# Attention on one core: values multiplied per quad of heads, scores from 32 rows per head

### What does this kernel compute?

```python
# x (4, 512, 128), ctx (4, 77, 96)
q = layernorm(x) @ Wq.T + bq                    # 16 heads x 8
k, v = split(ctx @ Wkv.T + bkv)                 # per head 8 + 8
att = softmax(einsum('blhd,bmhd->blmh', q, k) / sqrt(8), axis=2)
x = x + einsum('blmh,bmhd->blhd', att, v).reshape(b, l, d) @ Wo.T + bo
h = layernorm(x)
probs, chosen = top-2 of softmax over experts(h @ gate_w.T)
x = x + sum over the chosen e: probs * ((silu(h @ wg[e].T) * (h @ wu[e].T)) @ wd[e].T)
```

### What does the change do?

Step V is made once for a quad, behind the scores of every second pair, and issues its four products together, each in its own column group of the array. Step S passes 32 partitions of keys and queries to each product in place of all 128. The waits count quads accordingly.

```diff
-            if n:
-                steps.append(("V", (n - 1) // PAIRS, (n - 1) % PAIRS))
+            if n and n % 2 == 0:
+                steps.append(("V", (n - 2) // PAIRS, (n - 2) % PAIRS // 2))
...
                     for g in range(2 * (n % 2), 2 * (n % 2) + 2):
-                        last = nc.tensor.matmul(st[0:M, g, :], ks[:, i, b, g, :], qs[b % 2][:, i, :], start=True, stop=True)
+                        r = slice(32 * g, 32 * g + 32)
+                        last = nc.tensor.matmul(st[0:M, g, :], ks[r, i, b, g, :], qs[b % 2][r, i, :], start=True, stop=True)
                     last.then_inc(s_s, 1)
                 elif kind == "V":
-                    n = PAIRS * b + s[2]
-                    i = s[2] // 2
+                    i = s[2]
+                    n = QD * b + i
                     pe.wait_ge(s_vp, 1)
-                    if s[2] % (PAIRS // 2) == 0 and n:
-                        pe.wait_ge(s_osb, n // (PAIRS // 2))
-                    pe.wait_ge(s_e, n + 1)
-                    for g in range(2 * (n % 2), 2 * (n % 2) + 2):
+                    if i % 2 == 0 and n:
+                        pe.wait_ge(s_osb, n // 2)
+                    pe.wait_ge(s_e, 2 * n + 2)
+                    for g in range(G):
                         last = nc.tensor.matmul(opv[32 * g:32 * g + 32, :], vp[:, b, i // 2, i % 2, g, :],
-                                                ex[:, n % ER, g % 2, :], start=(i % 2 == 0), stop=(i % 2 == 1),
+                                                ex[:, (2 * n + g // 2) % ER, g % 2, :], start=(i % 2 == 0), stop=(i % 2 == 1),
                                                 tile_position=(0, 32 * g))
                     last.then_inc(s_pv, 1)
...
                     if n >= ER:
-                        act.wait_ge(s_pv, n - ER + 1)
+                        act.wait_ge(s_pv, (n - ER) // 2 + 1)
...
-                elif kind == "V" and s[2] % (PAIRS // 2) == PAIRS // 2 - 1:
-                    hf = s[2] // (PAIRS // 2)
-                    act.wait_ge(s_pv, PAIRS * b + s[2] + 1)
+                elif kind == "V" and s[2] % 2 == 1:
+                    hf = s[2] // 2
+                    act.wait_ge(s_pv, QD * b + s[2] + 1)
```

### What does the profiler show before the change?

How to read it: one execution, slowest core, us unless ns; L and a number is a source line. 1 busy time by engine, 2 the same in 40 slices (tenths; PEclk the granted TensorE clock), 3 DMA queues, 4 the chain that set the end, 5 groups by cost and what they waited for, 6 DMA issues and landing times.

```text
span 327.0 us, 5548 instructions
## 1 busy us (share of the span) xinstructions
PE 254.9 (78%) x1353; PEld 179.6 (55%) x1354; DVE 151.4 (46%) x551; ACT 133.2 (41%) x229; POOL 102.8 (31%) x113
## 2 busy tenths in 40 slices
PE   6074799778888987997980359999999999999800
PEld 6033564334434433333870327888888888888700
DVE  6046906625544844245359003445554454555316
ACT  1047056657435444373114013544445554444300
POOL 3103102445010542551555700323333332333320
PEclk9667559979968999589696576999999999999975
DMA  1549300023100010100101210111111111111038
GB/s 45 156 143 398 91 10 0 0 78 126 64 8 1 26 49 0 36 33 0 43 25 33 91 34 18 41 36 48 49 48 43 41 42 37 49 49 41 15 122 265
DMA packets 20070, 19.87 MB, mean 61 GB/s; under 512 B 2978, under 2 KB 16615, under 8 KB 20054
## 3 DMA queue, kind: packets, MB, share of 16 engines
q1 hardware_dynamic: 17206, 15.17, 15.5%
q0 software_dynamic: 2272, 4.24, 3.9%
q10 hardware_dynamic: 576, 0.27, 0.3%
HBM read 13.13 MB, written 6.73 MB: 61 GB/s over the span
## 4 chain that ended last, share of the span: by engine, by line
PE 62%; DVE 16%; DMA 7%; issue 6%; POOL 3%; SPq 3%; ACT 1%; POOLq 0%; DVEq 0%; ACTq 0%
PE work L605 10%; PE opv L514 9%; PE st L584 6%; PE st L586 6%; PE st L585 6%; DVE nmx L794 4%; PE st L504 4%; DMA osb<-stack_dram 3%; PE opv L593 3%; PE work L593 2%; SPq L293 2%; PE work L522 2%; POOL xg L414 2%; DMA yr<-xb,ridx 2%; PE work L489 2%
## 5 line engine op out<-in xcount | busy, mean ns | idle before, releaser
L438 POOL DMA_INDIRECT yr<-xb,ridx x39 | 38.2, 978 | 87.6 <-DVE xb L908 87.6
L414 POOL DMA_INDIRECT xg<-xs,row x32 | 35.2, 1099 | 40.5 <-DVE row L872 32.1
L605 PE MATMUL work<-wd_s,xnT 128*128 x312 | 41.4, 276 | 1.0 <-DVE xb L908 1.0
L682 ACT ACTIVATE ex<-st 77x1024 f32<-77x1024 f32 x32 | 32.6, 1019 | 22.0 <-PE st L504 21.7
L718 ACT ACTIVATE qt<-st 128x512 f32<-128x512 f32 x39 | 23.3, 599 | 42.3 <-PE st L586 42.3
L897 DVE TENSOR_TENSOR qs_odd<-work,qs_odd 128x128 fp32r<-128x128 f32 x39 | 11.4, 291 | 61.2 <-ACT qs_odd L722 61.2
L605 PEld LDWEIGHTS work<-wd_s,xnT 128*128 128x128 f32 x312 | 37.9, 192 | 1.4 <-issue 1.4
L514 PE MATMUL opv<-ex,vp 77*32 77x512 f32 x128 | 38.2, 678 | 0.2
L584 PE MATMUL st<-split,qs_odd 128*128 x78 | 35.8, 459 | 1.5 <-DVE qs_odd L897 1.5
L794 DVE TENSOR_REDUCE nmx<-work 128x4 f32<-128x308 f32 x64 | 26.6, 472 | 20.7 <-PE work L489 20.6
L586 PE MATMUL st<-split,qs_odd 128*128 x78 | 31.9, 410 | 0.0
(11 more groups left out here) (140 smaller groups left out, 395.9 us busy)
## 6 DMA issues: line engine op xcount, KB each, us to landing
wgu_s<-wgu_dram SPq DMA_DIRECT2D x8, 512.0 KB, 3.6
xb<-xg SPq DMA_DIRECT2D x39, 65.0 KB, 1.9
wd_s<-wd_dram SPq DMA_DIRECT2D x8, 256.0 KB, 7.0
xs<-yr SPq DMA_DIRECT2D x4, 512.0 KB, 5.5
xb<-x_dram SPq DMA_DIRECT2D x4, 256.0 KB, 8.1
out_dram<-x SPq DMA_DIRECT2D x4, 256.0 KB, 2.5
yr<-xb,ridx POOLq DMA_INDIRECT x39, 2.2
osb<-stack_dram SPq DMA_DIRECT2D x1, 512.0 KB, 9.4
```

The lines of the kernel that those rows point to most:

```text
L414: pool.indirect_dma_start(out=xg, out_offset=bass.IndirectOffsetOnAxis(ap=row[:, t, k:k + 1], axis=0), in_=xs[:, t, k, :], in_offset=None) ...
L438: pool.indirect_dma_start(out=yr, out_offset=bass.IndirectOffsetOnAxis(ap=ridx[:, c % 2:c % 2 + 1], axis=0), in_=ysb[:, c % 2, :], in_offs ...
L605: last = nc.tensor.matmul(work[1][:, 0:D], hT[:, c % 2, P * n:P * n + P], wd_s[:, bass.ds(down_e, 1), D * n:D * n + D].rearrange("p a n -> ...
L682: nc.scalar.activation(ex[:, n % ER], st[0:M, 2 * (n % 2):2 * (n % 2) + 2, :], ACT.Exp, scale=SCALE).then_inc(s_e, 1)
```

### How long did it take before?

| | before |
|---|---|
| three executions | 333.75, 332.9, 327.97 us; median 332.9 us |
| profiled execution: time, span | 328.74 us, 327.0 us |
| mean granted clock of TensorE in it | 0.856 |
| TensorE matmul busy | 254.9 us (78% of the span) |
| TensorE weight load busy | 179.6 us (55%) |
| VectorE busy | 151.4 us (46%) |
| ScalarE busy | 133.2 us (41%) |
| GpSimd busy | 102.8 us (31%) |
| chain that ended last, by engine | TensorE 62%, VectorE 16%, DMA 7% |

### What was expected?

The prediction took TensorE to bound the stage: at most 16.8 us off the values and 4 us off the scores, a ceiling of about 21 us, two thirds of it, 14 us, off 332.9, so 319 us; range 309 to 330 us.

### What happened to the run time?

The kernel now needs 1.8% more time.

| | before | changed |
|---|---|---|
| first measurement, 10 executions each | median 332.8 us (327.97 to 336.11) | median 337.64 us (334.32 to 341.14) |
| ratio to before, with its 95% interval | | 1.0181 [1.0116, 1.0245] |
| measured again, on another chip | median 330.63 us (13 executions) | median 335.03 us (4 executions) |
| ratio there | | 1.0153 [1.0081, 1.0224] |

The change makes the kernel 1.5 to 1.8% slower. The ratios compare only executions within 1.5% of their kernel's fastest, so they are not quotients of the medians. The first profile of the changed kernel fell on an execution of 343.31 us, above the ten of the table; so the profile shown here is of the second measurement, an execution of 335.06 us with a span of 331.7 us (before: 328.74 and 327.0 us, 4 us under its median). The mean granted clock is 0.77 in it, 0.856 in that of before.

A forecast was written before the change was run, and what follows sets the result against it.

The forecast's parts named there:

- TensorE sets the pace of the stage, until a wait takes its place: Between 73 and 150 us: TensorE busy 32.29 of 37 and 34.41 of 40 us, so less TensorE work shortens the stage.
- the fixed order, as the prediction feared: In the changed stage: the order of the work is fixed, so some of the saving comes back as waits.
- Four column groups cost as much as two; 16.8 us go: Values: a quad costs the 1.05 us of a pair; 16 quads replace 32 pairs, saving at most 16.8 us.
- Row tiles overlap about half, 4 us: Scores: full overlap would save up to 0.27 us x 32 = 8.6 us; half is counted, 4 us.
- Of this ceiling two thirds come through, 14 us: Values and scores together: ceiling about 21 us, of which about two thirds, 14 us, come off 332.9 us.
- the lower clock was expected of a less busy array: TensorE in the changed stage: a less busy array may get a lower clock, as at 150 to 198 us (0.72).
- The strongest way to the other side: Values' column groups do not run together, or tiled products lower the whole stage's clock to 0.72, outweighing the saving: 338 us.
- Slower by over 2%: Whole kernel: the changed kernel takes over 2% longer than before; chance 0.08.
- within 2%: Whole kernel: the changed kernel's time stays within 2% of before; chance 0.26.

### Why was the prediction wrong?

The forecast was 319 us, from 309 to 330; measured were 337.64 us, 1.8% above before (1.0116 to 1.0245 times as long).

The main cause is the granted clock of TensorE. Scores on 32 rows in place of 128 lower it: between 60 and 160 us it is 0.87 before and 0.65 with the change. With the row tiles alone, and values still per pair, it was 0.66, and four executions took 344.65 to 357.74 us beside a median of 331.5; with the quads alone, and scores on 128 rows, it was 0.74, and the kernel took 327.7 us. So the row tiles turn a gain of 0.85% into a loss of 1.5 to 1.8%.

*TensorE sets the pace of the stage, until a wait takes its place.* Right in part. From 110 to 150 us it was busy 34.41 us before and 34.54 with the change. But over the whole attention, from the first scores to the last values, it stood idle 20.30 us, where it was 15.65. With the quads alone this was 22.07 us, with the row tiles alone 10.45, so these waits came with the quads; whether by the fixed order, as the prediction feared, or because TensorE had less to do, no run tells.

*Four column groups cost as much as two; 16.8 us go.* Right at the full clock: a quad takes 1.06 us, a pair took 1.05. From start to start it is 1.00 us for a quad and 0.98 for a pair, so 32 x 0.98 - 16 x 1.00 = 15.4 us. The Trainium skill, "TensorE: Matmul & The Clock Gate", Part 3, says that matmuls in different tiles of the array run at the same time; the trace agrees, 1.06 us for four heads.

*Row tiles overlap about half, 4 us.* Right at the full clock: from start to start a pair of scores takes 0.38 us and took 0.52, 0.14 x 32 = 4.5 us.

*Of this ceiling two thirds come through, 14 us.* This step failed. The ceiling held at the full clock (15.4 + 4.5 = 19.9 us for the 21 forecast). The third that was held back, 7 us, had to cover waits and a lower clock together, and the lower clock was expected of a less busy array. The clock alone took about 21 us (an estimate: 19.9 us of products went, and TensorE was still busy 95.39 us of the attention, where it was 94.27), and the waits 4.65 us more. Ten of the 16 quads ran at half the clock, 1.94 us each, and the products that the change does not touch grew: those for the maxima from 19.7 to 23.7 us in all. With the quads alone 15.4 us of products were saved at the full clock and 3.8 us of time: at a clock of 0.77 over the attention TensorE was busy only 7.88 us less, and 6.42 us of that came back as idle time.

*The strongest way to the other side: the column groups do not run together, or tiled products lower the clock over the stage to 0.72; 338 us.* The half on the clock is what happened, with 0.66 over the attention; the column groups did run together. The time is near 338 us by luck, since no sum stood behind that figure. Slower by over 2% had a chance of 0.08; the 1.8% measured count as within 2%, which had 0.26. The trace of before had the warning: a pair of values took 1.05 us at one place and 1.92 at another, so the stage already lost its clock now and then:

```profile
131.55 1.92 PE L514 MATMUL opv<-ex,vp 77*32 77x512 f32 x4
```

*Why fewer rows, and not less time on TensorE?* Three changes tell. With scores on 64 rows, where the two heads share a tile and nothing overlaps, the kernel took 366.1 us, 1.109 times before, at a clock of 0.58: no product was shortened, and TensorE was idle less (9.58 us of the attention, before 15.65). With the quads and a second copy of the scores over the first, the kernel took 345.5 us when that copy had 32 rows and 328.5 us when it had 128, at clocks of 0.71 and 0.90, though both copies together took nearly the same time at the full clock (1.02 and 0.98 us a pair). And with 65 rows in every second pair, which took 0.55 us from start to start and so did not show the extra time of the 64-row tile (0.61, before 0.52), three of four executions took 342.3 to 346.2 us, about as long as with 64 (345.3 to 347.2), beside 331.8 before; the fourth took 333.7, within the range of before. So the loss of clock without less work is shown; that it comes from the number of rows, and not from the form in which the array takes products on 64 or 32 rows as tiles, is shown for three executions of four.

The Trainium skill, "TensorE: Matmul & The Clock Gate", Part 1, says that the low clock is the default "and activity releases the throttle", and warns of idle gaps. The first half fits these runs. Idle gaps do not tell them apart: by its records the changed kernel was busy 4.00 us in 4.00 at a clock of 0.50, twice in a row, and the kernel with scores on 64 rows was idle less than before at a clock of 0.58.

Still open: which part of the 0.13 of clock that the quads alone lose comes from the shorter values and which from their new place in the order. More 128-row products bring it back to 0.90 with the column groups in place, so it is not the column groups as such; and with idle time nearly unchanged (20.95 us beside 22.07), so it is not the idle time alone.

### What carries over to other kernels?

Zeros that fill the array's rows can be worth more than the time they seem to waste: before a product is cut to fewer rows, read the granted clock of its stage, and price every duration there at both levels. When TensorE stays as busy as before and gets fewer records done, look at the clock ahead of the waits, and then add up the idle time of the whole stage, since a few rows of waits can hide its growth. Quads of column groups are worth keeping here (0.85% alone), the row tiles are not.

### What did the runs show of the hardware?

Scores on 64 of 128 rows made the whole kernel 1.109 times as long, where this changed neither the number nor the order of products. Adding 14.4 us of 128-row products to the quads cost 0.8 us, while the granted clock rose from 0.74 to 0.90. A pair on 64 rows took 0.61 us to the start of the 128-row product behind it, a pair on 65 rows 0.55 and on 128 rows 0.52. Executions of one kernel could differ by more than 3%: the row tiles alone took from 344.7 us at a mean clock of 0.773 to 357.7 at 0.728 and 0.723.
